# Scan of a delta-rule attention: keys' squares summed by TensorE, block results copied by VectorE

### Which function is being tuned?

```python
q, k, v, beta_pre = jnp.split(normed @ w_qkvb + b_qkvb, 4, axis=-1)
beta = jax.nn.sigmoid(beta_pre)
k = k / jnp.maximum(jnp.linalg.norm(k, axis=-1, keepdims=True), NORM_EPS)
def step(S, inp):                                   # one of 1024 steps
    q_t, k_t, v_t, beta_t = inp
    retrieval = jnp.einsum('bhij,bhj->bhi', S, k_t)
    S = S + jnp.einsum('bhi,bhj->bhij', beta_t * (v_t - retrieval), k_t)
    o_t = jnp.einsum('bhij,bhj->bhi', S, q_t)
    return (S, o_t)
...                                                 # out projection, residual, then the experts
```

### What does the change do?

The sum of the squares leaves VectorE: TensorE adds the 16 slices of `sq` with 16 matmuls against the identity, into 64 spare columns of the PSUM tile GH, in block 3 behind that block's projection; ScalarE reads it there. The copy of each block's result to `U` leaves ScalarE and is done by VectorE in the next block, between the first half's product and its reduction. The reduction's wait for that copy goes. SQUARES (3), NORMS (3) and NORMALIZE (4) keep their blocks.

```diff
-        ss, inv = sb("ss", [P, WIN]), sb("inv", [P, WIN])
+        inv = sb("inv", [P, WIN])
...
+        ss = GH[:, NB * (PAIRS + QPAIRS):NB * (PAIRS + QPAIRS) + WIN]
...
             def norms(w):
                 act.wait_ge(ss_ready, w + 2)
-                act.activation(inv[:], ss[:], ACT.Sqrt).then_inc(norm_ready, 1)
-
-            def copy_u(n, i):
-
-                act.wait_ge(outer_ready[1], n + 2)
-                if later(n, R):
-                    act.wait_ge(o_in_ready, n - R + 2)
-                act.copy(U[:, i % R], Up[i % 2]).then_inc(uc_ready, 1)
+                act.activation(inv[:], ss, ACT.Sqrt).then_inc(norm_ready, 1)
...
+            def sum_squares(w):
+
+                pe.wait_ge(sq_ready, w + 2)
+                pe.wait_ge(KQ_ready, w * MB + 1)
+                for j in range(HD):
+                    last = pe.matmul(ss, m["ident"][:], sq[:, :, j], start=j == 0, stop=j == HD - 1)
+                last.then_inc(ss_ready, 1)
...
                     if not last:
+                        if b == SQUARES:
+                            sum_squares(w + 1)
                         if 0 <= b - G_AT < G_PARTS:
...
+            sum_squares(0)
             sum_g(0, 0, HD)
...
-            def squares(w):
-                v.wait_ge(sq_ready, w + 2)
-                v.tensor_reduce(ss[:], sq[:], AX.X, ALU.add).then_inc(ss_ready, 1)
-
...
-                if b == SQUARES and k == 2:
-                    squares(w)
                 if b == NORMALIZE:
                     normalize(w, s, k)
...
                             v.wait_ge(v_ready, n + 2)
-                            if later(n, 2):
-                                v.wait_ge(uc_ready, n)
                         v.tensor_reduce(diff[b % 2][:, h], prod[:, b % 2, half[h]], AX.X, ALU.add, negate=True
...
+                    def copy_u(n, b):
+
+                        if later(n, R):
+                            v.wait_ge(o_in_ready, n - R + 2)
+                        v.tensor_copy(U[:, b % R], Up[b % 2]).then_inc(uc_ready, 1)
+
                     at = n * STEPS
                     retrieve(0)
+                    if b > 0 or later(n, 1):
+                        copy_u(n - 1, (b - 1) % NB)
                     free(0)
                     reduce(0, at + 2)
```

More of the change, by code:

```diff
@@ L580, in window @@
                     n = w * NB + i
-                    if i > 0 or later(n, 1):
-                        copy_u(n - 1, (i - 1) % NB)
                     copy_state(n, i)
@@ L632, in _ @@
             window(NWIN - 1, 1, NWIN // 2 - 1, last=True, normalizes=False, turns=False, projects=False)
-            copy_u(BLOCKS - 1, NB - 1)
             for i in range(NO - 2, NO):
@@ L1022, in _ @@
                 v.memset(X[..., a * MB + a + 1:(a + 1) * MB], 0.0).then_inc(x_ready, 1)
-            squares(0)
             for k in range(3):
@@ L1032, in _ @@
             window(NWIN - 1, 1, last=True)
+            v.wait_ge(u_ready, BLOCKS * 2 + 1)
+            v.tensor_copy(U[:, (BLOCKS - 1) % R], Up[(BLOCKS - 1) % 2]).then_inc(uc_ready, 1)
 def attn_out(nc, m, x, scan_dram, w_out, b_out):
```

### What does the profiler show before the change?

The page is one execution under the profiler, slowest core; times in us unless marked ns, Lnnn a source line. Parts: engine busy times, 40 slices in busy tenths (PEclk is TensorE's granted clock), DMA queues, the critical chain, the costliest instruction groups (busy, mean ns, idle before and its releaser), DMA issues. The chain is left out here.

```text
span 2272.6 us, 39635 instructions
## 1 busy us (share of the span) xinstructions
PE 1823.1 (80%) x11264; PEld 1439.0 (63%) x11264; DVE 1700.3 (75%) x4155; ACT 850.1 (37%) x2348; POOL 1323.7 (58%) x1082
## 2 busy tenths in 40 slices
PE   6488988988889889888888887765688886777875
PEld 3376766767767767677677676654555553566664
DVE  6699999889988988989989999973544544545542
ACT  2245454444444544544544433225033331222221
POOL 0277877868868768678777787747000000455554
PEclk9699999999999999999999999997889998898888
DMA  8212212122122122221311220007352122577773
GB/s 230 95 29 84 66 38 85 32 64 78 35 76 75 38 67 52 61 65 31 94 57 38 65 66 10 10 10 229 91 151 76 66 84 77 141 178 176 174 172 75
DMA packets 280791, 189.69 MB, mean 83 GB/s; under 512 B 177697, under 2 KB 272033, under 8 KB 278561
## 3 DMA queue, kind: packets, MB, share of 16 engines
q1 hardware_dynamic: 261040, 161.28, 24.5%
q0 software_dynamic: 12288, 18.88, 4.9%
q10 hardware_dynamic: 7280, 7.34, 1.0%
HBM read 116.92 MB, written 70.55 MB: 82 GB/s over the span
## 5 line engine op out<-in xcount | busy, mean ns | idle before, releaser
L646 PE MATMUL sc_S<-sc_outer,ident 128*128 128x128 f32 x4096 | 591.0, 291 | 213.0 <-DVE sc_outer L1000 178.2
L646 PEld LDWEIGHTS sc_S<-sc_outer,ident 128*128 128x128 f32 x4096 | 509.5, 196 | 359.4 <-issue 187.4
L869 POOL TENSOR_TENSOR sc_sqp<-sc_Sc,sc_lanes 128x1024 f32<-128x1024 f32 x256 | 519.6, 2029 | 142.8 <-ACT sc_Sc L555 140.1
L978 DVE TENSOR_REDUCE sc_DU<-sc_prod 128x32 f32<-128x544 f32 x512 | 370.5, 724 | 40.9 <-DVE sc_prod L966 37.1
L966 DVE TENSOR_TENSOR sc_prod<-sc_S,sc_lanes 128x512 f32<-128x512 f32 x512 | 351.0, 685 | 55.9 <-PE sc_S L646 34.0
L1000 DVE TENSOR_TENSOR sc_outer<-sc_DU,sc_lanes 128x512 f32<-128x512 f32 x512 | 352.8, 689 | 17.1
L555 ACT COPY sc_Sc<-sc_S 128x128 f32<-128x128 f32 x512 | 191.8, 387 | 392.1 <-DVE sc_prod L966 391.7
L851 POOL TENSOR_TENSOR sc_uq<-sc_U,sc_KQ 128x256 f32<-128x256 f32 x256 | 196.8, 769 | 174.6 <-ACT sc_U L504 174.6
L653 PE MATMUL sc_OT<-ident,sc_sqp 128*128 128x128 f32 x2048 | 271.7, 277 | 0.0
L653 PEld LDWEIGHTS sc_OT<-ident,sc_sqp 128*128 128x128 f32 x2048 | 238.8, 144 | 0.0
L700 PE MATMUL sc_pj<-pj_W,pj_nT 128*128 128x512 f32 x448 | 237.6, 613 | 0.7 <-ACT sc_pj L525 0.7
(11 more groups left out here) (188 smaller groups left out, 2839.0 us busy)
## 6 DMA issues: line engine op xcount, KB each, us to landing
sc_lanes<-lanes_dram SPq DMA_DIRECT2D x16, 2048.0 KB, 8.2
lanes_dram<-sc_stage SPq DMA_DIRECT2D x112, 256.0 KB, 4.1
wgu<-in_L_ffn_w_gate_dram SPq DMA_DIRECT2D x64, 192.0 KB, 3.1
wgu<-in_L_ffn_w_up_dram SPq DMA_DIRECT2D x64, 192.0 KB, 3.6
wd<-in_L_ffn_w_down_dram SPq DMA_DIRECT2D x64, 192.0 KB, 3.8
rows_dram<-rt_rows SPq DMA_DIRECT2D x16, 640.0 KB, 3.3
scan_dram<-sc_ow SPq DMA_DIRECT2D x16, 512.0 KB, 4.2
x_again<-in_L_attn_x_dram SPq DMA_DIRECT2D x8, 1024.0 KB, 11.9
```

The costliest lines, as they stand in the source:

```text
L646: last = pe.matmul(S[h][:, 0:HI * HD].rearrange("p (i j) -> p i j", j=HD), m["ident"][:], outer[:, h, :, t, :], start=False, stop=t == MB ...
L869: pool.tensor_tensor(sqp[:, g, :, r].rearrange("p j (t i) -> p j t i", i=HD), Sc[:, b % RS].rearrange("p j (o i) -> p j o i", o=1) .broadc ...
L978: v.tensor_reduce(diff[b % 2][:, h], prod[:, b % 2, half[h]], AX.X, ALU.add, negate=True).then_inc(step[h], 1)
```

### What were the times without the change?

| | us |
|---|---|
| median of 3 runs | 2268.25 |
| lowest, highest | 2265.12, 2277.51 |
| the profiled execution: its own time | 2274.35 |
| its span in the trace | 2272.6 |
| PE busy | 1823.1 (80%) |
| DVE busy | 1700.3 (75%) |
| POOL busy | 1323.7 (58%) |
| ACT busy | 850.1 (37%) |
| `sq` summed on DVE, x16 | 1.207 each |
| `U` copied on ACT, x256 | 54.1 in all |

### What happened to the run time?

The edit cost 4.2% of the run time.

The changed kernel takes 2369.14 us (median of 4 runs, 2363.89 to 2375.57) beside 2272.69 us before (2265.12 to 2277.51), a ratio of 1.0424 with a 95% interval of 1.0396 to 1.0452: some 96 us slower. The profiled execution took 2375.57 us, its span 2373.8.

The account below looks back on a forecast made before the run. The prediction took the scan's block to be bounded by VectorE. It summed 2268 + 84 (wait in block 4) + 2.5 (first window's sums) + 3 (copies) = 2357 us, range 2330 to 2388.

Parts of the forecast that it names:

- 32 instructions of 64 columns take about 3.7 us: TensorE behind block 3's projection: 16 float32 matmuls, two instructions each, estimated from four instructions taking 0.46 us.
- The reduction of block 4 starts 5.6 us later in each window, 84 us: Block 4, VectorE's max waits for root and sums: reduction near 935.7, not 930.08; 15 x 5.6 = 84 us.
- the 0.22 us counted for it: Block 4's norms: time from the end of TensorE's sums to ScalarE's square root, put at 0.22 us.
- The first window's sums cost 2.5 us more: At the start, the first window's sums on TensorE instead of VectorE: 3.7 - 1.2 = 2.5 us more.
- The copies cost 0 to 0.05 us each: VectorE, between product and reduction: 256 copies of 128x64 barely lengthen the gap, some 3 us in all.
- The way to the other side: Matmuls pipeline to 1 us (43 us), dropped wait closes every block's 0.2 us gap (51 us back): about 2262 us; faster 0.04.

### Why was the prediction right in the main, and where its steps missed?

The kernel became slower, by 96 us where 89 were forecast (2369.14 us measured, 2357 forecast, inside 2330 to 2388). The main cause is a wait: in block 4 of 15 windows VectorE stands for some 6.2 us for the norms, because its max comes right behind the block's first product and needs sums that now run on TensorE, behind the output transposes and the projection. With the sums alone moved the kernel took 2360.29 us beside 2278.13, which is 82 of the 96 us. With the same sums put ahead of the transposes and the projection the wait fell to 4.24 us and the ratio from 1.0424 to 1.0255; with the normalizing at the end of the block it fell to 1.87 us and the ratio to 1.0277.

- **"32 instructions of 64 columns take about 3.7 us":** they took 3.71 us. Their weight loads, end to end, fill that time: 31 loads took 3.54 us, 0.114 us each. The Trainium skill, "TensorE: Matmul & The Clock Gate", section "LDWEIGHTS", has a weight load go by its columns; an estimate by its formula for 128 of them is 128 / 1.2 = 107 ns, and the trace agrees within 7% there. At the scan's start, at a granted clock of 0.50, 32 loads took 6.90 us, 0.216 us each, twice that estimate, and the measurement decides.
- **"The reduction of block 4 starts 5.6 us later in each window, 84 us":** blocks 3 and 4 together got 75.5 us longer, 5.0 us in each of 15 windows. The mechanism is as forecast, and the size 0.6 us a window too high. (The forecast's own terms add up to 935.79 us, which is 5.7 us later.) A part is the hand-over to the root: the 0.22 us counted for it were the end of ScalarE's table load in the kernel before (928.20 + 1.28 = 929.48, the root at 929.50). After the change that load is long done, and the root starts 0.04 us behind the sums. Also, the sums start 0.16 us before the projection's last matmul has ended, and at both ends of the scan blocks 3 and 4 grew by only 4 to 5 us a window, in the middle by 5.3.
- **"The first window's sums cost 2.5 us more":** they cost 5.9. From the end of ScalarE's squares to the scan's first product it is 3.65 us before and 9.52 after. The forecast took their rate from the middle of the scan, where the granted clock is 1.00 (2.4 GHz). At the start it is 0.50 (1.2 GHz), and the same 32 instructions took 7.09 us. This step failed.
- **"The copies cost 0 to 0.05 us each":** the sign was wrong, because the sum put the wait that goes with the copies at nothing. The copy lies in the gap between the block's first product and its reduction, as forecast, but in the loop the reduction starts 0.06 to 0.07 us sooner, and the blocks without other events got about 9 us shorter in all. What shortened the gap is the wait for ScalarE's copy that was taken out: in block 4, where the copy lies 6 us earlier, the reduction starts 0.07 us after the max with that wait, in the kernel with the sums alone moved, and 0.00 us after it without. In the four windows outside the loop the gap is 0.03 to 0.04 us before and 0.05 after, so the copy itself adds about 0.01.
- **Not forecast: a second stop of VectorE behind the turn of its loop,** 14.6 us in 5 turns. It comes with the copies, not with the sums: with the sums alone it is not there, with the copies alone it is, and that kernel took 0.4% more than before. It goes when 64 instructions ahead of the scan shift VectorE's program, and the copies are then worth 0.6%. So it hangs on where the loop lies in the program, not on the work in it.
- **Not forecast: slow matmuls behind the wait.** TensorE stands for 3.96 us while VectorE catches up, the granted clock falls from 1.00 to 0.75 and then to 0.68 in the next two stretches of 6 us, and an update takes 3.78 us where it took 2.40. Block 5, which needs that update, lost 2.8 us in all. With a stand of 2.01 us, in the kernel with the sums first, the update behind it took 2.40 us in 8 of 15 windows. Block 7 lost 2.2 us, but not by this: with the sums alone moved, where the updates are as slow, it lost nothing. Some 1.5 us of it are a short stop at "issue" in six windows, of 0.34 us each, which the kernel before does not have.

So the total came out near with misses on both sides, which is partly luck. Between the two profiled spans (101 us) the forecast had 8 us too much for the wait and 12 too much for the copies, against 3 us missing in the first sums, 14 at the loop's turns and 5 in blocks 5 and 7. Another 1 us stands ahead of the sums and 8 us behind the scan, where nothing changed; no run explains the 8, and that part differs by up to 15 us between the seven kernels. The way to the other side, 1 us of sums and a gap closed by 0.2 us, did not come: 3.71 us of sums, and a gap closed by a third of that.

### What carries over to other kernels?

When work moves to another engine, follow its result to the first instruction that waits for it, and put the move's price there: queue ahead, work, hand-overs. Here 1.21 us of VectorE were saved and 6.18 us of waiting bought, though TensorE had idle time, because the consumer was left right behind block 4's first product; a consumer one block later was not tried. Before crediting or blaming a small change in a loop, look at stops ended by "issue" behind the loop's turn: with the copies alone moved, shifting the code by 64 instructions was worth 1% of the kernel, more than the copies themselves (0.6%).

### What did the runs show of the hardware?

- **Where a loop lies in the program costs time.** Every kernel here stops for 2.4 to 2.8 us on VectorE at 5 turns of the loop; four of the seven stop again, for 2.6 to 3.8 us, a few instructions later. In each of these 20 second stops a packet of 8 KB of the instruction queue q14 ends 1.5 to 1.6 us before VectorE goes on, and in each of the 35 first stops one does so 1.2 to 1.8 us before. In the kernel before and with the sums alone moved, neither with a second stop, the first stop has two such packets in 4 of 5 turns. The Trainium skill, "Runtime: NRT & Kernel Launch", section "Instruction fetch mechanics", says that a taken branch to code that is no longer held makes the engine fetch it by DMA before it goes on. The traces agree with it, as does the shift of the code by 64 instructions that removes the second stop. They do not name the engine whose code q14 carries; that VectorE waits for it is argued from the steady distance. A load of the next window's lanes, 2 MB, also runs at that moment; whether it lengthens the stop was not tried.
- **A wait costs VectorE time in the loop even when its semaphore is long set.** Taking one out of three ahead of the reduction gave 0.07 us a block; outside the loop nothing was gained (a gap of 0.03 to 0.04 us with it, 0.05 without it and with the copy).
- **VectorE's product can wait for GpSimd's.** The 128x1024 product of two SBUF operands took 1.22 us at the start of the scan and 2.81 to 2.94 us in the 15 windows in which VectorE's normalizing was moved to the end of block 4, where it starts just behind a GpSimd product: GpSimd's ends at 979.28 + 2.02 = 981.30, VectorE's at 979.46 + 2.93 = 982.39, 1.09 us later, and in all 15 windows 1.08 to 1.09. The Trainium skill, "SBUF — State Buffer", section "SBUF: two separate sides", calls the port pair of the two engines an exclusive lock, held for the whole instruction; the trace agrees: what VectorE takes behind GpSimd's end is nearly the 1.22 us that its product takes alone.
